# A five-layer graph network: 64-column messages for the fourth layer, fewer sorted edges in the third, one-hots two batches ahead

### Which function is being tuned?

```python
def _sage_mean(h, src, dst, Wl, Wr, b):
    msg = h[src]
    agg = jax.ops.segment_sum(msg, dst, num_segments=N)
    cnt = jax.ops.segment_sum(jnp.ones((src.shape[0], 1), h.dtype), dst, num_segments=N)
    mean = agg / jnp.maximum(cnt, 1.0)
    out = mean @ Wl + b + h @ Wr
    return _l2norm(out)

h = _sage_mean(x, src, dst, Wl1, Wr1, b1)               # p = 2: 64 -> 128 columns
mu = jnp.mean(h, axis=0)
var = jnp.mean((h - mu) ** 2, axis=0)
h = gamma1 * (h - mu) * jax.lax.rsqrt(var + BN_EPS) + beta1
h = jax.nn.relu(h)
out = _sage_mean(h, src, dst, Wl2, Wr2, b2)             # p = 3: 128 -> 64 columns
out = _l2norm(out + x)
```

### Which lines change?

In the third layer, 64 supers are sorted and 132 gathered (before 84 and 112), as in the fourth. After the third layer a new pass, `messages`, takes each unit's normalized rows, applies shift, scale and relu, multiplies by both weights at once (`wlr2`), and writes 64-column messages (`g_tab`), their bf16 parts (`g_parts`) and the node's own product with bias (`r_tab`). The fourth layer gathers and sums `g_tab`, 64 columns wide; shift and relu of gathered rows and the making of parts within it are taken out. Both layers use one layout for cells (192 part columns, two cells a pair), one-hots are made two batches ahead, and loads run four batches ahead. Sorting in the first layer is spread over two steps for each super.

```diff
-CELL_LAYERS = {2: (112, 29), 3: (132, 35)}
+CELL_LAYERS = {2: (132, 35), 3: (132, 35)}
-SORT_STEP = 40
-COUNT_SUPERS = 3 * CELL_SUPERS
+SORT_STEP = 60
+COUNT_SUPERS = 4 * CELL_SUPERS
-WIDTH = {2: PARTS * D, 3: PARTS * H}
-PAIR = {2: 2, 3: 1}
+WIDTH = PARTS * D
+PAIR = 2
 LAG = {2: 2, 3: 1}
-PX_BUFS = {2: 6, 3: 3}
-GP_BUFS = 3
+PX_BUFS, SROW_BUFS = 5, 4
+S_BUFS, D_BUFS = 3, 4
+HOT_AHEAD, LOAD_AHEAD = 2, 4
+GP_BUFS = 4
+HT_BUFS = 4
...
+            def messages():                                   # SyncE
+                def load(u):
+                    b = u % HT_BUFS
+                    if u >= HT_BUFS:
+                        sp.wait_ge(msg_hot, u - HT_BUFS + 1)
+                    sp.dma_start(HTB[:, b, :], turned(u)).then_inc(ht_in[b], 16)
+                sp.wait_ge(stored[2], all_stored(2))
+                for u in range(HT_BUFS):
+                    load(u)
+                for u in range(UNITS):
+                    sp.wait_ge(msg_copied, u + 1)
+                    sp.dma_start(rows_of(g_tab, u), MESSAGES[u % 2][0:HALF, :, 0:D]).then_inc(msg_out[u % 2], 16)
+                    if u + HT_BUFS < UNITS:
+                        load(u + HT_BUFS)
+                    sp.wait_ge(msg_split, 4 * u + 4)
+                    sp.dma_start(g_parts[0:HALF, u, :], PARTS_X[0:HALF, u % 2, :]).then_inc(g_parts_out[u % 2], 16)
...
                     if p == 3:
-                        pool.wait_ge(stored[2], all_stored(2))
+                        messages_out(pool)
...
+            def messages():                                   # ScalarE
+                def take(u):
+                    rows_ = MESSAGES[u % 2][0:HALF, :, :]
+                    act.wait_ge(msg_made, u + 1)
+                    if u >= 2:
+                        act.wait_ge(msg_out[u % 2], 32 * (u // 2))
+                        act.wait_ge(msg_split, 4 * (u - 1))
+                    copy(rows_, MESSAGE_P[u % 2].rearrange("p (a c) -> p a c", a=2)).then_inc(msg_copied, 1)
+                    act.wait_ge(msg_copied, u + 1)
+                    act.dma_start(rows_of(r_tab, u), rows_[:, :, D:2 * D]).then_inc(msg_out[u % 2], 16)
+                act.wait_ge(bn_ready, 1)
+                for u in range(UNITS):
+                    act.wait_ge(ht_in[u % HT_BUFS], 16 * (u // HT_BUFS + 1))
+                    if u >= 2:
+                        act.wait_ge(msg_made, u - 1)
+                    nc.scalar.activation(POS[:, u % 2 * UNIT:(u % 2 + 1) * UNIT], HTB[:, u % HT_BUFS, :], ACT.Relu,
+                                         bias=BSH[:, 0:1], scale=BSC[:, 0:1]).then_inc(msg_hot, 1)
+                    if u:
+                        take(u - 1)
+                take(LAST)
...
-                        nc.scalar.activation(G[:, s % SLOTS, 0:chunks, :], G[:, s % SLOTS, 0:chunks, :], ACT.Relu)\
-                          .then_inc(bn_relu, 1)
...
                 def batch(g, s):
                     if g and g % BATCHES == 0:
                         add_cells(p, g // BATCHES - 1, s)
-                    if p == 3 and g + 1 < BATCHES:
-                        make_parts(g + 1)
-                    cell_hot_of(p, g + 1)
+                    cell_hot_of(p, g + HOT_AHEAD)
...
-                    if p == 3:
-                        shift_straight(s, s % SLOTS)
...
+            def messages():                                   # TensorE
+                for u in range(UNITS):
+                    pe.wait_ge(msg_hot, u + 1)
+                    if u >= 2:
+                        pe.wait_ge(msg_copied, u - 1)
+                    bank, hot = MESSAGE_P[u % 2], u % 2 * UNIT
+                    for a in range(2):
+                        mm(bank[:, a * H:(a + 1) * H], POS[:, hot + a * HALF:hot + (a + 1) * HALF], wlr2[:, :], a == 0,
+                           False)
+                        last = mm(bank[:, a * H + D:(a + 1) * H], ONES[0:1, 0:HALF], sb2r, False, a == 1)
+                    last.then_inc(msg_made, 1)
...
-                        if p == 2:
-                            mm(WIN_SUM, rows_[:, 0:2 * D], hot, first, False)
-                            last = mm(WIN_SUM[0:D, :], rows_[:, 2 * D:3 * D], hot, False, final)
-                        else:
-                            for part in range(PARTS):
-                                last = mm(WIN_SUM, rows_[:, part * H:(part + 1) * H], hot, first and part == 0,
-                                          final and part == PARTS - 1)
+                        mm(WIN_SUM, rows_[:, 0:2 * D], hot, first, False)
+                        last = mm(WIN_SUM[0:D, :], rows_[:, 2 * D:3 * D], hot, False, final)
```

More of the change, by code:

```diff
@@ L132 @@
 BATCHES_BEFORE = {2: 0, 3: BATCHES * (WINDOWS - SUPERS_OF[2] // CELL_SUPERS)}
-PAIRS_BEFORE = {p: before * BATCH // PAIR[2] for p, before in BATCHES_BEFORE.items()}
+PAIRS_BEFORE = {p: before * BATCH // PAIR for p, before in BATCHES_BEFORE.items()}
 WINDOWS_BEFORE = {p: before // BATCHES for p, before in BATCHES_BEFORE.items()}
+assert not any(BATCHES_BEFORE[3] % k for k in (PX_BUFS, SROW_BUFS, PAIR))
 BATCHES_AT = {p: batches_by_step(p) for p in CELL_LAYERS}
@@ L343, in gnn_kernel @@
         o += P
-        assert o <= N - SORTED * UNITS
+        assert o <= N - SORTED * UNITS // 2
         o = 0
[L347 to L364, removed]
+        PX = HT[:, 0:PX_BUFS * BATCH * WIDTH].bitcast(BF16).rearrange(
+            "p (b i a c) -> p b i a c", b=PX_BUFS, i=BATCH, a=2)
+        o += PX_BUFS * BATCH * WIDTH
+        SROW = half_words(o, SROW_BUFS, BATCH * P, F16)
+        o += SROW_BUFS * BATCH * P // 2
+        HOT_S = HT[:, o:o + S_BUFS * BATCH * P].bitcast(BF16).rearrange("p (b a e) -> p b a e", b=S_BUFS, a=2)
+        o += S_BUFS * BATCH * P
+        HTB = HT[:, o:o + HT_BUFS * UNIT].rearrange("p (b n) -> p b n", b=HT_BUFS)
+        HOT_D = HT[:, o:o + D_BUFS * BATCH * COLS // 2].bitcast(BF16).rearrange(
+            "p (b i n) -> p b i n", b=D_BUFS, i=BATCH)
+        o += D_BUFS * BATCH * COLS // 2
+        PARTS_X = half_words(o, 2, 2 * WIDTH, BF16)
+        PICKED = half_words(o, GP_BUFS, PAIR * WIDTH, BF16)
+        o += GP_BUFS * PAIR * WIDTH // 2
+        RU = HT[:, o:o + 2 * D].rearrange("p (a c) -> p a c", a=2)
+        o += 2 * D
+        assert o <= N - SORTED * UNITS // 2
         EDGE_ROWS = ACT_ROWS + len(ACT_TABLE)
@@ L395, in gnn_kernel @@
         bet = sb("bet", [P, 1])
[L396 to L397 removed]
+        wlr2 = sb("wlr2", [P, 2 * D])
+        FOLD = sb("FOLD", [P, D])
         wrel = sb("wrel", [D, R * D])
@@ L519, in gnn_kernel @@
         x2_split, x2_parts_out = sem("x2_split"), sem("x2_parts_out")
-        ht_in = sem("ht_in")
-        px_in = [sem(f"px_in{b}") for b in range(max(PX_BUFS.values()))]
-        srow_in = [sem("srow_in0"), sem("srow_in1")]
+        ht_in = [sem(f"ht_in{b}") for b in range(HT_BUFS)]
+        msg_hot, msg_made, msg_copied = sem("msg_hot"), sem("msg_made"), sem("msg_copied")
+        msg_split = sem("msg_split")
+        msg_out = [sem("msg_out0"), sem("msg_out1")]
+        g_parts_out = [sem("g_parts_out0"), sem("g_parts_out1")]
+        ru_in = sem("ru_in")
+        px_in = [sem(f"px_in{b}") for b in range(PX_BUFS)]
+        srow_in = [sem(f"srow_in{b}") for b in range(SROW_BUFS)]
         cell_hot = sem("cell_hot")
@@ L527, in gnn_kernel @@
         window_added = sem("window_added")
[L528 to L534, removed]
+        l3_products, l3_scaled = sem("l3_products"), sem("l3_scaled")
         l3_map, l3_map_copied = sem("l3_map"), sem("l3_map_copied")
@@ L577, in pairs_covering @@
         def pairs_covering(p, g):
-            return PAIRS_BEFORE[p] + -(-BATCH * (g + 1) // PAIR[p])
+            return PAIRS_BEFORE[p] + -(-BATCH * (g + 1) // PAIR)
         def px_landed(p, g):
-            b, first = g % PX_BUFS[p], 0 if p == 2 else BATCHES
-            earlier = len(range(b, BATCHES_BEFORE[p], PX_BUFS[2]))
-            return 16 * (earlier + len(range(b, g + 1, PX_BUFS[p])) - len(range(b, first, PX_BUFS[p])))
+            return 16 * ((BATCHES_BEFORE[p] + g) // PX_BUFS + 1)
         def srow_landed(p, g):
-            return 16 * (BATCHES_BEFORE[p] // 2 + g // 2 + 1)
+            return 16 * ((BATCHES_BEFORE[p] + g) // SROW_BUFS + 1)
         def starts_of(eng, registers, s):
@@ L629, in row_starts @@
         def row_starts(eng, registers, p, r, e):
-            starts = (SRC_E, WIDE_E, SRC_E, WIDE_E, IDX3_E)[p]
+            starts = (SRC_E, WIDE_E, SRC_E, SRC_E, IDX3_E)[p]
             eng.reg_load(registers, starts[r:r + 1, e:e + len(registers)])
@@ L648, in row_buffer_free, with messages_out @@
                 eng.wait_ge(summed, BASE[p] + SLOTS + before + 1)
-        tabs = [x, far_tab, x2_tab, h_tab, rel_tab]
-        STORE = [16, 16, 32, 64, 16]
+        tabs = [x, far_tab, x2_tab, g_tab, rel_tab]
+        STORE = [16, 16, 16, 64, 16]
         def all_stored(p):
             return STORE[p] * (UNITS + 1)
+        def messages_out(eng):
+            for out_ in msg_out:
+                eng.wait_ge(out_, 32 * (UNITS // 2))
```

(135 more changed lines are left out.)

219 lines of the change are left out of this document (62 added, 157 removed).

### What does the profiler show before the change?

One profiled execution on the slowest core, in us unless ns is written; L12 is line 12 of the kernel. 1 busy time (PEld: TensorE's weight loads), 2 busy tenths in 40 slices (PEclk: granted clock), 3 DMA queues, 4 the chain that ended last, 5 costly groups with the idle time before them and its releaser, 6 DMA issues.

```text
span 9826.3 us, 131949 instructions
## 1 busy us (share of the span) xinstructions
PE 5787.9 (59%) x31232; PEld 4379.0 (45%) x31233; DVE 3782.0 (38%) x8447; ACT 1893.4 (19%) x4165; POOL 6141.1 (62%) x6486
## 2 busy tenths in 40 slices
PE   4576675556666666688888236666666633333333
PEld 3444454446666666555555223434443422222222
DVE  3355552224444444455555333444444311111111
ACT  1111111111111111122222123333333300000000
POOL 6766557767777777765655324444444357777777
PEclk6555556557777777788888657778778755555555
DMA  3111111123333333355555224444444311111111
GB/s 74 34 28 27 27 27 35 35 47 98 98 97 98 98 98 97 105 136 135 135 132 131 60 84 146 142 144 150 147 149 146 106 38 30 30 30 30 30 30 29
DMA packets 544865, 813.71 MB, mean 83 GB/s; under 512 B 200060, under 2 KB 343256, under 8 KB 544010
## 3 DMA queue, kind: packets, MB, share of 16 engines
q0 software_dynamic: 207424, 296.93, 14.7%
q1 hardware_dynamic: 200459, 408.44, 13.0%
q10 hardware_dynamic: 136191, 99.81, 3.3%
HBM read 706.10 MB, written 98.49 MB: 82 GB/s over the span
## 4 chain that ended last, share of the span: by engine, by line
POOL 37%; PE 16%; issue 15%; DMA 14%; DVE 10%; SPq 5%; ACT 3%; ACTq 1%; DVEq 0%; POOLq 0%
POOL G L832 37%; PE PH L1980 9%; DMA HT<-src_rows 9%; SPq L640 3%; PE NB L1980 3%; PE PAG L1980 2%; DMA GROWS<-h_tab 2%; PE NA L1980 2%; DVE HT L1815 2%; DMA HT<-h_tab 2%; DVE HT L1747 1%; SPq L632 1%; ACTq L884 1%; DVE HT L1764 1%; SPq L742 1%
## 5 line engine op out<-in xcount | busy, mean ns | idle before, releaser
L1980 PE MATMUL PH<-HT 128*128 128x288 bf16 (+6 forms) x12902 | 2494.2, 335 | 1380.9 <-DVE HT L1815 522.9
L1980 PE MATMUL PAG<-OH,G 128*64 128x96 f32 (+2 forms) x9910 | 1519.8, 332 | 1832.9 <-DMA G<-rel_tab,IDX 986.2
L1980 PEld LDWEIGHTS PH<-HT 128*128 128x128 bf16 (+4 forms) x12902 | 1549.1, 152 | 2304.2 <-ACT HT L869 550.5
L1980 PEld LDWEIGHTS PAG<-OH,G 128*64 128x64 f32 (+2 forms) x9910 | 1393.7, 209 | 1951.8 <-issue 1904.8
L832 POOL DMA_INDIRECT G<-in_x,SRC x1525 | 1453.9, 953 | 688.2 <-issue 451.1
L832 POOL DMA_INDIRECT G<-h_tab,SRC x1040 | 984.7, 947 | 1392.0 <-PE PAG L1980 1074.8
L832 POOL DMA_INDIRECT G<-rel_tab,IDX x1507 | 1422.1, 944 | 574.6 <-issue 459.8
L832 POOL DMA_INDIRECT G<-far_tab,SRC x1527 | 1442.2, 944 | 485.0 <-issue 465.3
L1424 DVE TENSOR_TENSOR AGG<-AGG,PAG 128x96 f32 (+2 forms) x832 | 205.9, 247 | 2807.0 <-PE PAG L1980 2801.7
L832 POOL DMA_INDIRECT G<-x_tab,SRC x883 | 837.9, 949 | 534.4 <-PE PAG L1980 270.8
L1980 PE MATMUL PAG<-OH,HT 128*128 128x96 f32 x3126 | 613.3, 377 | 521.4 <-ACT HT L1120 521.4
(11 more groups left out here) (240 smaller groups left out, 4827.8 us busy)
## 6 DMA issues: line engine op xcount, KB each, us to landing
HT<-h_parts SPq DMA_DIRECT2D x150, 937.5 KB
HT<-x_parts SPq DMA_DIRECT2D x210, 468.8 KB
GROWS<-rel_tab SPq DMA_DIRECT2D x4096, 0.2 KB
HT<-src_rows SPq DMA_DIRECT2D x370, 160.0 KB
GROWS<-in_x SPq DMA_DIRECT2D x3584, 0.2 KB
rel_tab<-STG ACTq DMA_DIRECT2D x200, 250.0 KB
GROWS<-far_tab SPq DMA_DIRECT2D x3072, 0.5 KB
GROWS<-rel_tab ACTq DMA_DIRECT2D x3072, 0.2 KB
```

The lines of the kernel that those rows point to most:

```text
L1980: return nc.tensor.matmul(dst, lhsT, rhs, start=start, stop=stop, skip_group_check=True)
```

### What were the times without the change?

| | |
|---|---|
| median of three runs | 9816.29 us (9815.36 to 9822.09) |
| profiled execution, own time | 9828.25 us |
| its span | 9826.3 us |
| busy PE / DVE / ACT / POOL | 59% / 38% / 19% / 62% |
| gathers: first, second, third, fourth, fifth layer | 1525, 1527, 883, 1040, 1507 |
| part transfers of third and fourth layer | 210 of 468.8 KB, 150 of 937.5 KB |
| source-row transfers | 370 of 160.0 KB |

### Faster or slower?

The edit saved 10.9% of the run time.

| | before | after |
|---|---|---|
| median of four runs | 9819.19 us (9815.36 to 9832.08) | 8752.02 us (8745.67 to 8773.95) |
| ratio | | 0.8915, 95% interval 0.8897 to 0.8933 |
| profiled span | 9826.3 us | 8743.7 us |
| HBM read and written | 706.10 and 98.49 MB | 574.09 and 93.56 MB |
| busy PE / DVE / ACT / POOL | 59% / 38% / 19% / 62% | 62% / 39% / 17% / 72% |

What follows compares the result with a forecast made beforehand. Gathers on POOL, themselves held back by waits, were taken to set the pace in the third and fourth layers. These with pass and tails fall from 3810 to 3265 us, saving 545: 9270 us, range 9110 to 9450.

Steps and rivals of the forecast that it cites:

- the sum: Third and fourth layers with ramp, pass and tails: 3810 us before, 3265 after, saving 545 us, so 9270 us.
- The fourth layer waits for something other than work: Fourth layer: 2.13 us a gather with PE only 66% busy; PE waited 382.5 us, VectorE 351.7 us.
- One-hots and source rows come earlier: Third and fourth layers: the change brings both earlier, against waits of 207.7 us for one-hots and 351.7 us mostly for source rows.
- The fall from 1632 to 960 columns a cell: Fourth layer: streamed columns per cell fall from 1632 to 960, counted as relief of its waits; no separate time given.
- 1.37 and 1.42 us a gather: Intervals after the change: 1.37 us in the third layer (1425 us in all), 1.42 in the fourth (1480 us).
- 180 us for the pass, and 180 for fills and tails: New pass after the third layer: 50 units at 3 to 4 us, 180 us; fills and tails another 180 us.
- The first layer stays: First layer, with less to sort, was claimed to keep its time: no gain counted.
- 3810 us: Third and fourth layers before the change: about 1360 and 2215 us, plus about 235 us of ramp and tails.

### Why was the prediction wrong?

The direction was right, and so was the reading that the fourth layer waited for something other than work; the size was not: forecast 9270 us (9110 to 9450), measured 8752.02. The step that failed is the sum: it put the gain of the first layer at nothing (measured 208 us) and sized the two layers' intervals and the new pass too high (293 us together). Two of the causes that it counted among the gains, deeper loads and fewer streamed columns, could be left out of the changed kernel at no cost clear of noise.

The main cause of the gain is the fourth layer, 2454 to 1470 us, where the gathers no longer wait for TensorE's sums (1075 us of waits before, 84 after). For 594 of these 984 us runs show that what fed TensorE was late, not its own work.

- **"The fourth layer waits for something other than work": right.** Two feeds were shown, by leaving them out of the kernel before. With half the part bytes alone the kernel took 9427.7 us and the fourth layer 394 us less: a batch put 937.5 KB of parts on SyncE's queue ahead of 160 KB of source rows, which landed 19 to 25 us after their issue, and VectorE's wait for them went from 243.9 to 20.6 us in 1200. The forecast saw this wait; it did not see that the chunks brought row by row on the same queue were late as well, for which VectorE's wait went from 107.4 to 16.4 us. With the shift and relu of gathered rows left out as well, the kernel took 9234.3 us and the layer another 200 us less. The Trainium skill, "DMA: Bandwidth & Descriptors", section "Queues, rings and completion order", states that each DMA engine consumes the descriptors of a ring in their order. The trace agrees, as the same transfer of rows came in time once the transfer ahead of it was halved.
- **"One-hots and source rows come earlier", counted among the gains: wrong for the added depth.** With the depths of source rows and one-hots, and how far ahead they are loaded and made, put back to the old ones in the changed kernel it took 8741.0 us, no slower than the whole change. With 64-column messages two buffers of source rows are enough. What more buffers alone would have given the kernel before is not known: with four of them, loaded ahead of the parts, it took 9988.7 us, 179 more, but there SyncE stood 292.4 us in 1200 waiting for a free one, with the parts behind it.
- **The fall from 1632 to 960 columns a cell, counted among the gains: wrong in the changed kernel.** With 1632 columns streamed again in it, it took 8766.2 us; its fourth layer was 21 us longer. TensorE had slack, and its granted clock rose from 0.83 to 0.93.
- **1.37 and 1.42 us a gather: mis-sized.** The third layer gathers at 1.26 us (1310 us from first to last gather against a forecast 1425), the fourth at 1.33 (1382 against 1480). The forecast left a margin for dense work that was not needed: the second layer had shown a pace of 1.26 us, and with the waits gone both layers come to it or near it. That the third layer reaches it because it has fewer batches to a super (210 over 112 before, 160 over 132 after) is argued, not shown: the old depths did not undo it (1311 us), and the split was not put back alone.
- **"180 us for the pass, and 180 for fills and tails": too much.** Between the last gather of the third and the first of the fourth layer lie 192 us (39 before), 130 of them TensorE's products of the pass, 2.6 us a unit and not 3 to 4. The pass is bound by TensorE, at a granted clock of 0.50, and not by its stores. The tail of the fourth layer is 88 us. The pass seems to pay for itself, though no run isolates it: the first ten supers, which made the parts before, started about 135 gathers in 420 us, some 240 us more than these take at the 1.33 us of the changed kernel.
- **"The first layer stays": wrong, the largest single miss, 208 us.** The changed spacing of the sort was in the diff and was passed over as less work. With the sort put back to one super a step the kernel took 8907.5 us, 155 more, and its first layer 146 more. The first layer's windows before showed it: while the sort ran, about 125 gathers started in 200 us, against 160 outside it.

These errors sum up: 208 for the first layer, 115 and 98 for the two paces, and 80 for the pass and tails make 501 of the 518 us between forecast and result. The two layers before were also put at 3810 us where the trace has 3847, which covers the rest, as the profiled executions and the medians differ by some 20 us.

What stays open: of the fourth layer's 984 us, 394 and 200 are shown by those two runs. Of the other 390, some 230 lie in the layer's first 420 us, where the parts were made (143 gathers in the run without shift and relu, 190 us of them at the pace of the changed kernel); that is read from windows and no run isolates it. The last 160 us, the step from 1.51 to 1.33 us a gather, were not isolated either. They go with what else the change does at once: two cells to a copy (800 of ScalarE's copies of picked rows in both layers where there were 1325), more buffers of parts (five for three in this layer) and of picked rows (four for three), which no run put back, source rows for which VectorE again waited 109.9 us in 1000 in the run without shift and relu, and half-wide gathers.

### What carries over to other kernels?

A gather-bound layer that misses its own pace should be priced from the wait that holds the gathers, down to the pace that another layer of the same kernel shows, and not to a cautious share of it. Here two small transfers that VectorE waited for came only as early as the large one on the same queue let them: halving the large one was worth 394 us. Four buffers for one of the small ones, loaded first, cost 179 us, and once the large one was halved the added depth was worth nothing. So the waits behind one queue are to be looked up for all the transfers on it, not for the one that is waited for longest. Background work that is spread over more steps can be free where the same work in fewer steps is not (160 gathers in 200 us against 124), so a changed spacing in a diff has to be looked up in the windows of the stage that it sits in.

### What did the runs show of the hardware?

More matmuls cost TensorE less than their share: with 38% more of them in the fourth layer it was busy 12.5% longer, the granted clock rose from 0.83 to 0.93 and the gathers kept their pace within 2% (835 for 848 in 1140 us). In the pass TensorE was busy for the whole of five 20 us windows in a row and was still granted 0.50, the lower of its two levels (1.2 GHz); its products there are float32 with a mean of 497 ns for 128 columns, in turn with products of one row. A gather of 128 rows took POOL 0.944 us in the median with rows of 512 bytes (fourth layer before) as with rows of 256 (after).
